# Four aggregates of a graph layer, projected in the edge stage before they are stored, and a node stage that only adds the projected row

### Which function is being tuned?

```python
# layer 0: N = 50000 nodes, E = 50000 edges sorted by dst, D = 128; h = relu(layernorm(x))
ea = edge_attr @ W_ee + b_ee
m = concatenate([h[dst], h[src], ea]) @ W_pre + b_pre
cnt = segment_sum(1, dst);  deg = maximum(cnt, 1)
mean = segment_sum(m, dst) / deg
std = sqrt(relu(segment_sum(m * m, dst) / deg - mean * mean) + EPS)
mx = where(cnt > 0, segment_max(m, dst), 0);  mn = the same with min
agg = concatenate([mean, mx, mn, std])                      # 4 * D columns
avg_log = mean(log(cnt + 1));  s_log = log(deg + 1)
scaled = concatenate([agg, agg * (s_log / avg_log), agg * (avg_log / s_log)])
x = x + (concatenate([h, scaled]) @ W_post + b_post) @ W_lin + b_lin
# then three more graph layers (attention, GCN, three hops of LightGCN), which the change leaves alone
```

### Which lines change?

The edge stage now runs the four-way projection itself. It multiplies the running sums by the inverse of the running edge count, makes variance and root there, multiplies mean, max, min and std (still channels by edges, so no turning back) by `w_agg`, mixes the three scalings, adds the bias and stores one row of 128 values for an edge in place of 512. Edge attributes are turned two groups ahead of the messages, and a column of ones in them carries `c_pre`. The setup makes the running counts, their inverses and logarithms for every edge, and the row that a node without edges reads. The node stage turns h0, multiplies it by `w_node` (512 columns: the self part, and W_a through the mean, max and min blocks of `w_agg` in three scalings), copies three of the four parts out scaled by per-node factors, one [128, 128] tile at a time, and adds them to x and the gathered row.

```diff
         b0_tab = dram("b0_tab", (NPAD, D))
-        e0_tab = dram("e0_tab", (NPAD + 1, 4 * D))
+        e0_tab = dram("e0_tab", (NPAD + 1, D))
...
                     sp.dma_start(node_row[:, :], node_tab.rearrange("g o -> o g")).then_inc(stored, 16)
-                    sp.wait_ge(stored, 128)
+                    sp.wait_ge(inv_made, 1)
+                    sp.dma_start(inv_tab, edge_inv[:, :]).then_inc(stored, 16)
+                    sp.wait_ge(none_made, 1)
+                    sp.dma_start(e0_tab[ZERO_ROW:ZERO_ROW + 1, :], none_row[:, :]).then_inc(stored, 16)
+                    sp.wait_ge(stored, 160)
...
+                    v.tensor_tensor_scan(run_len[:, :], kept8[:, :], units[:, :], 0.0, ALU.mult, ALU.add)
+                    link(v.tensor_tensor_scan(unbroken[:, :], kept8[:, :], units[:, :], 1.0, ALU.mult, ALU.mult))
...
+                    def add_bias(g, u, r):
+                        drained(pool, res_out, u, r)
+                        pool.sem_inc(sent, 1)
+                        ready(pool, mixed, g, TPG)
+                        pool.sem_inc(sent, 1)
+                        pool.tensor_tensor(res[:, u], mixed_rows[:, u], row_bc(c_post[:, :]), ALU.add).then_inc(res_there, 1)
+                    unrolled(gather, (3, add_bias))
...
+                        freed(sp, mean_sqs, g)
+                        t = inv_tab[g:g + 1, :] if isinstance(g, int) else inv_tab[bass.ds(g, 1), :]
+                        sp.dma_start(inv[:, u, :], t.to_broadcast([P, ROWS])).then_inc(inv_in[u], 16)
...
-                    def turn_back(g, u, r):
-                        for q in range(4):
-                            pe.wait_ge(scanned[q], g + 2)
-                            passed(pe, taken[q], g)
-                            for k in range(TPG):
-                                ins = pe.transpose(pr[q][:, k * P:(k + 1) * P], run[q][:, u, k * P:(k + 1) * P],
-                                                   ident[:, :])
-                            ins.then_inc(back[q], 1)
-                    pipeline(pe, (1, messages), (0, turn_ea), (2, turn_back))
+                    def project(g, u, r):
+                        ready(pe, means, g)
+                        pe.wait_ge(scanned[3], g + 2)
+                        pe.wait_ge(scanned[2], g + 2)
+                        ready(pe, std_there, g)
+                        for k in range(TPG):
+                            if not (isinstance(g, int) and g == 0):
+                                pe.wait_ge(mixed, g * TPG + (k + 1 - TPG))
+                            for q, tile in enumerate((mean, run[3], run[2], std)):
+                                ins = pe.matmul(py[k][:, :], tile[:, u, k * P:(k + 1) * P],
+                                                w_agg[:, q, :, :].rearrange("p j n -> p (j n)"), start=(q == 0), stop=(q == 3))
+                            ins.then_inc(prod, 1)
+                    pipeline(pe, (2, messages), (0, turn_ea), (4, project))
...
-                    pipeline(v, (1, scans))
+                    def averages(g, u, r):
+                        landed(v, inv_in, u, r)
+                        v.wait_ge(scanned[0], g + 2)
+                        freed(v, squares, g)
+                        v.tensor_tensor(mean[:, u, :], run[0][:, u, :], inv[:, u, :], ALU.mult).then_inc(means, 1)
+                        v.wait_ge(scanned[1], g + 2)
+                        passed(v, var_there, g)
+                        v.tensor_tensor(mean_sq[:, :], run[1][:, u, :], inv[:, u, :], ALU.mult).then_inc(mean_sqs, 1)
+                    def variance(g, u, r):
+                        ready(v, mean_sqs, g)
+                        ready(v, squares, g)
+                        passed(v, floored, g)
+                        v.tensor_tensor(var[:, :], mean_sq[:, :], square[:, :], ALU.subtract).then_inc(var_there, 1)
+                    def mix(g, u, r):
+                        freed(v, res_there, g)
+                        for k in range(TPG):
+                            v.wait_ge(parted, g * TPG + (k + 1))
+                            v.scalar_tensor_tensor(out=mixed_rows[:, u, k, :], in0=py[k][:, 2 * D:3 * D],
+                                                   scalar=column(edge_alog, g, k), in1=part[:, u, k, :],
+                                                   op0=ALU.mult, op1=ALU.add).then_inc(added, 1)
+                        for k in range(TPG):
+                            v.wait_ge(added, g * TPG + (k + 1))
+                            v.tensor_tensor(mixed_rows[:, u, k, :], mixed_rows[:, u, k, :], py[k][:, 0:D], ALU.add)\
+                                .then_inc(mixed, 1)
+                    pipeline(v, (0, scans), (0, averages), (0, variance), (1, mix))
...
-                    def take_back(g, u, r):
-                        for q in range(4):
-                            ready(act, back[q], g)
-                            if q == 0:
-                                drained(act, res_out, u, r)
-                            act.copy(res[:, u, :, q, :], pr[q][:, :].rearrange("p (k d) -> p k d", k=TPG))\
-                                .then_inc(taken[q], 1)
+                    def deviation(g, u, r):
+                        ready(act, means, g)
+                        passed(act, var_there, g)
+                        act.activation(square[:, :], mean[:, u, :], ACT.Square).then_inc(squares, 1)
+                        ready(act, var_there, g)
+                        passed(act, std_there, g)
+                        act.activation(dev[:, :], var[:, :], ACT.Relu).then_inc(floored, 1)
+                        ready(act, floored, g)
+                        freed(act, prod, g, TPG)
+                        act.activation(std[:, u, :], dev[:, :], ACT.Sqrt, bias=eps[:, :]).then_inc(std_there, 1)
+                    def parts(g, u, r):
+                        freed(act, mixed, g, TPG)
+                        for k in range(TPG):
+                            act.wait_ge(prod, g * TPG + (k + 1))
+                            act.activation(part[:, u, k, :], py[k][:, D:2 * D], ACT.Copy, scale=column(edge_log, g, k))\
+                                .then_inc(parted, 1)
 
                     def store(g, u, r):
-                        ready(act, taken[3], g)
-                        act.dma_start(edge_rows_of(e0_tab, g), res[:, u, :, :, :].rearrange("p k q d -> p k (q d)"))\
-                            .then_inc(res_out[u], 16)
-                    pipeline(act, (1, gates), (0, take_ea), (3, store), (2, take_back))
...
+                    pipeline(act, (2, gates), (0, take_ea), (2, deviation), (3, parts), (5, store))
...
-                        pool.sem_inc(sent, 1)
-                        freed(pool, mix1, g)
-                        pool.sem_inc(sent, 1)
-                        pool.tensor_tensor(xc[:, u], x[:, u], row_bc(c_post[:, :]), ALU.add).then_inc(xc_there, 1)
-                    unrolled(gather, add_bias)
+                    unrolled(gather_steps(pool, e0_tab, agg, last_i, got, sent, lambda p, g: freed(p, summed, g)))
...
-                    def times_a(g, u, r):
+                        freed(pe, h0t_there, g)
+                        turn(pe, pt[u], h0[:, u], turned)
+                    def project(g, u, r):
                         ready(pe, h0t_there, g)
-                        passed(pe, a_biased, g)
+                        passed(pe, mix0, g)
...
+                            pe.matmul(py[:, k, :, :].rearrange("p j n -> p (j n)"), h0t[:, u, k * P:(k + 1) * P], w_node[:, :, :].rearrange("p j n -> p (j n)"),
+                                      start=True, stop=True).then_inc(prod, 1)
+                    pipeline(pe, (0, turn_h0), (1, project))
...
-                    def aggregates(g, u, r):
...
+                        v.tensor_tensor(x1[:, u], x[:, u], agg[:, u], ALU.add).then_inc(summed, 1)
+                    def mix(g, u, r):
+                        ready(v, summed, g)
+                        ready(v, parted, g, TPG)
+                        v.tensor_tensor(x1[:, u], x1[:, u], py[:, :, 0, :], ALU.add).then_inc(mix0, 1)
+                        for j, (before_, after_) in enumerate(((mix0, mix1), (mix1, mix2), (mix2, x1_there))):
+                            ready(v, before_, g)
+                            v.tensor_tensor(x1[:, u], x1[:, u], part[:, u, :, j, :], ALU.add).then_inc(after_, 1)
...
-                    pipeline(v, (2, scales), (0, aggregates), (1, mix))
+                    pipeline(v, (0, base), (1, scales), (0, mix))
...
-                        freed(act, prod, g)
-                        act.copy(h0t[:, u, :], pt[:, :]).then_inc(h0t_there, 1)
...
+                        freed(act, prod, g, TPG)
+                        act.copy(h0t[:, u, :], pt[u][:, :]).then_inc(h0t_there, 1)
+                    def parts(g, u, r):
+                        freed(act, x1_there, g)
+                        for k in range(TPG):
+                            act.wait_ge(prod, g * TPG + (k + 1))
```

(131 more changed lines are left out.)

162 lines of the change are left out of this document (51 added, 111 removed).

### What does the profiler show before the change?

How to read it: one execution, slowest core, us unless ns; L and a number is a source line. 1 busy time by engine, 2 the same in 40 slices (tenths; PEclk the granted TensorE clock), 3 DMA queues, 4 the chain that set the end, 5 groups by cost and what they waited for, 6 DMA issues and landing times. The chain is left out here.

```text
span 7184.5 us, 112197 instructions
## 1 busy us (share of the span) xinstructions
PE 5143.1 (72%) x26059; PEld 3871.1 (54%) x26060; DVE 4640.0 (65%) x13261; ACT 2856.3 (40%) x6284; POOL 3874.2 (54%) x3845
## 2 busy tenths in 40 slices
PE   4653888899999998888577677776566367466466
PEld 2442666566666666555455544444465356355455
DVE  5985777566666666333699788886289236146269
ACT  2552656333333333444466555554122123122122
POOL 0003666333333332777566577775774577676776
PEclk8886888899999999899798888888577568578578
DMA  4554666443443433344455566666488369379379
GB/s 162 172 166 72 204 202 203 157 136 129 135 134 129 138 131 109 117 120 124 122 175 174 174 205 200 204 204 187 120 235 228 99 190 288 112 205 285 105 208 262
DMA packets 1206410, 1206.94 MB, mean 168 GB/s; under 512 B 227820, under 2 KB 910596, under 8 KB 1205985
## 3 DMA queue, kind: packets, MB, share of 16 engines
q1 hardware_dynamic: 846624, 493.13, 24.5%
q0 software_dynamic: 144512, 337.01, 17.7%
q10 hardware_dynamic: 215040, 374.17, 13.9%
HBM read 647.14 MB, written 559.12 MB: 168 GB/s over the span
## 5 line engine op out<-in xcount | busy, mean ns | idle before, releaser
L1912 PE MATMUL p_acc<-p_ring,p_hot 128*128 x6272 | 1285.5, 376 | 866.9 <-ACT p_hot L1898 783.5
L1912 PEld LDWEIGHTS p_acc<-p_ring,p_hot 128*128 128x128 f32 x6272 | 1153.0, 263 | 1000.1 <-issue 988.6
L1882 POOL DMA_INDIRECT p_ring<-z_tab,r_src_i x1176 | 1123.8, 956 | 516.4 <-issue 336.4
L1898 ACT CAST p_hot<-m_s 128x512 f32<-128x512 uint8 x784 | 481.5, 618 | 1677.2 <-POOLq L1888 1466.7
L1213 PE MATMUL n_py<-r_w_agg,n_aggt 128*128 128x384 f32 x3136 | 1077.7, 487 | 1.1 <-DVE n_x L1268 1.1
L1213 PEld LDWEIGHTS n_py<-r_w_agg,n_aggt 128*128 128x128 f32 x3136 | 567.4, 191 | 312.7 <-ACT n_aggt L1298 1.3
L1157 POOL TENSOR_TENSOR n_xc<-n_x,r_c_post 128x512 f32<-128x512 f32 x98 | 125.1, 1277 | 896.7 <-DVE n_x L1256 896.6
L425 ACT ACTIVATE n_h<-n_x,n_ln_shift,n_ln_scale 128x128 f32<-128x128 f32 x1176 | 484.1, 482 | 220.5 <-DVE n_ln_shift L418 220.5
L447 POOL DMA_INDIRECT e_rows<-b_tab,r_src_i x392 | 424.5, 1083 | 244.0 <-issue 137.7
L1359 POOL DMA_INDIRECT dn_tab<-m_dlog,r_first_i x392 | 421.6, 1076 | 177.3 <-issue 114.2
L447 POOL DMA_INDIRECT e_rows<-m_tab,r_src_i x392 | 374.6, 956 | 249.9 <-ACT e_scaled L1584 124.7
(11 more groups left out here) (308 smaller groups left out, 11324.0 us busy)
## 6 DMA issues: line engine op xcount, KB each, us to landing
e_tab<-e_res ACTq DMA_DIRECT2D x98, 1024.0 KB
e_tab<-e_res ACTq DMA_DIRECT2D x98, 776.0 KB
z_tab<-p_z SPq DMA_DIRECT2D x294, 256.0 KB
h_tab<-n_h ACTq DMA_DIRECT2D x196, 256.0 KB, 3.6
n_h<-h_tab SPq DMA_DIRECT2D x196, 256.0 KB
y_tab<-p_total SPq DMA_DIRECT2D x196, 256.0 KB
p_y<-y_tab SPq DMA_DIRECT2D x196, 256.0 KB
n_x<-in_x SPq DMA_DIRECT2D x194, 256.0 KB
```

The source lines that it names most:

```text
L1882: pool.indirect_dma_start(out=self.ring[:, slot * D:(slot + 1) * D], out_offset=None, in_=self.table[:, :], in_offset=bass.IndirectOffsetO ...
L1898: act.copy(self.hot[:, t % TPG, :], s8[:, t, :]).then_inc(self.hot_there, 1)
L1912: ins = pe.matmul(self.acc[:, bass.ds(node * D, D)], self.hot[:, t % TPG, k * P:(k + 1) * P], self.ring[:, bass.ds(at[s] * D, D)], start=F ...
```

### How long did it take before?

| | before |
|---|---|
| median of 3 runs | 7192.64 us |
| profiled execution: time | 7186.24 us |
| profiled execution: span | 7184.5 us |
| PE (TensorE) busy | 5143.1 us, 72% |
| DVE (VectorE) busy | 4640.0 us, 65% |
| ACT (ScalarE) busy | 2856.3 us, 40% |
| POOL (GpSimd) busy | 3874.2 us, 54% |
| mean granted TensorE clock | 0.837 |

### What was expected?

The prediction took ScalarE to bound the node stage and VectorE, with waits for ScalarE, the edge stage: 7192.6 - 700 + 565 + 10 = 7070 us, range 6930 to 7230 us.

### Did it help?

New time over old: 1.154, so slower.

The changed kernel takes 8300.85 us (median; 8290.16 to 8306.69), against 7191.16 us for the kernel before in the same comparison. The ratio is 1.154, 95% interval 1.152 to 1.156: 1110 us slower, where 120 us faster was forecast.

What follows compares the result with a forecast made beforehand.

Steps and rivals of the forecast that it cites:

- a node stage 700 us shorter: Node stage: with TensorE's 384-column products moved out, ScalarE bounds it at about 8.8 us a group, 860 us in all.
- an edge stage 565 us longer: Edge stage: VectorE's work plus waits for ScalarE take it from 639 us to 1215 us, 565 us more.
- a setup 10 us longer: Setup before the edge stage: the longer setup adds some 10 us.
- about 12.4 us a group: Edge stage after the change: VectorE's 9.2 us plus waits for ScalarE, 1215 us in all.
- 16 to a group at 0.34 us: Node stage before: 384-column products on TensorE, 696.2 us of a 1000 us window, said to bind that stage.
- 9.2, 1.35, 0.4 and about 1 us: Edge stage, per group: VectorE's work, ScalarE's relu and root, its first part, and the late start of the next scans.
- 8.8 forecast: Node stage, us a group: ScalarE's copies 4.7, normalisations 1.65, turning copy 0.6, root and stores 1.0, VectorE round trip 0.8.
- the 0.39 us counted: Node stage: time for each of twelve scaled copies on ScalarE, 4.7 us a group together.
- The rival named in the prediction: Edge stage: ScalarE's function-table loads or VectorE-ScalarE waits add 2.5 us a group, 245 us, kernel 7300 us; slower given 0.17.

### Why was the prediction wrong?

The prediction summed a node stage 700 us shorter, an edge stage 565 us longer and a setup 10 us longer, and came to 7070 us. The kernel took 8300.85 us.

**The main cause, which the prediction had nowhere.** A loop through the program orders of four engines closes once in every group of the edge stage. SyncE lists the load of the edge attributes behind the load of the inverse counts, and this one waits for the averages of the group two back. TensorE lists the turning of those attributes, wanted only two turns later, ahead of the projection. ScalarE lists the gates and squares that the next scans need behind the scaled copies of the projection, VectorE lists the mix ahead of those scans, and the scans come ahead of the next averages. So 6.0 us of scans and averages, 3.8 us of issue and landing, 12.7 us of turning and products and 3.1 us of last copy, gates and squares follow one another: 25.6 us in one group of the trace, 25.4 us on average. With nothing changed but the load of the inverse counts issued two turns later, the stage took 14.0 us a group and the kernel 7189.93 us; with nothing changed but the turning put after the projection on TensorE, 13.8 us and 7173.61 us. From the first scan to the last the stage took 2465.7 us with the loop and 1355.3 us without it: 1110 us, the whole of the measured slowdown. The step that failed is the sum "about 12.4 us a group" for the edge stage: it followed VectorE and ScalarE alone and gave TensorE and SyncE no place, as if their work hid behind the others' whatever the order it stood in. Measured: 25.4 us a group.

**The second miss, a term of the sum.** TensorE's own time in the edge stage was left out, and the figure that would have warned of it was misread: "16 to a group at 0.34 us". In the kernel before, a window of 1000 us in the node stage had 2028 records in 63 groups, 32 to a group, since each 384-column product leaves two records; 696.2 / 63 = 11.05 us a group was there to be read. Moved to the edge stage, the products take 10.3 us at the full clock, and with 2.7 us of messages and the turning they fill 13.49 us of every 13.8. Without the loop TensorE therefore sets the pace: 14.0 us against the forecast of 12.4, and the stage is 716 us longer than before (1355.3 against 639.4 us) and not 565. With 12 of the 16 products left out as well it ran at 11.3 us, at the pace of VectorE and ScalarE that the prediction followed; the 12.4 us was too high for these, and its own parts (9.2, 1.35, 0.4 and about 1 us) add up to 12.0.

**What held, and what held by luck.** The node stage took 8.5 us a group against 8.8 forecast, and became 709 us shorter against 700. But the prediction had ScalarE's own work set that pace, and ScalarE worked only 573.66 us of the stage's 895, 5.9 us a group; in a window of 600 us (70 groups) it waited 198.3 us for TensorE and VectorE, 2.8 us a group. Its [128, 128] scaled copies took 0.386 us as records but 0.28 us net (six in 1.70 us), less than the 0.39 us counted, and the waits, 1.3 us a group of them before those copies, took up the rest. TensorE in turn waited 161.8 us in that window for the loads of the rows that it turns. That the two errors nearly cancel is luck; which chain sets the 8.5 us was not tested. The setup grew by 10.4 us against 10.

**The rival named in the prediction** had the slower kernel at 7300 us through function-table loads or 2.5 us a group of waits between VectorE and ScalarE. The kernel was slower, but not by that path: root follows relu with no gap of that size in the trace of the changed kernel (0.63 and 0.72 us, 0.12 us apart), and the loop ran through SyncE, TensorE and ScalarE.

**What the change is worth in itself.** Without the loop the kernel ties with the one before (ratio 1.000, interval 0.9988 to 1.0012): 709 us gained in the node stage nearly pay for 716 us in the edge stage and 10 us of setup, and the later stages are 17 us shorter, for a reason that no run shows. The products were not saved, only moved; 50000 edges fill as many groups of 512 as 50000 nodes do.

### What carries over to other kernels?

When a stage is rebuilt, write down each engine's program order, DMA queues included, and follow one group around it: an operation that is needed late but listed early, behind a load that is itself listed behind a wait, ties otherwise independent groups together. Work that moves keeps its price: count the records per group of the busiest engine in the old stage and add them to that engine in the new one before asking which engine bounds it. When all engines idle at once, the largest wait on the page need not be the cause (here the landing of a store did end it, but the store was issued late by the same loop). Follow one period and split it at each hand-over.

### What did the runs show of the hardware?

A 384-column float32 product on TensorE left two records and took 0.64 us in all at a granted clock of 1.00, the 2.4 GHz level (four products in 2.58 us, from 2026.53 to 2029.11 below). After the 10 us in which TensorE had only waited, the first products of each group ran slower. The timeline of the changed kernel (start, duration, engine, line, operation), and its view by windows (length; busy us and records of TensorE, weight loads, VectorE, ScalarE and GpSimd; granted clock; DMA share; GB/s):

```profile
2022.22 1.64 PE L1160 MATMUL e_py<-r_w_agg,e_mean 128*128 128x384 f32 x2
...
2023.65 2.39 PE L1160 MATMUL e_py<-r_w_agg,e_run 128*128 128x384 f32 x4
...
2025.88 0.81 PE L1160 MATMUL e_py<-r_w_agg,e_std 128*128 128x384 f32 x2
...
2026.53 0.81 PE L1160 MATMUL e_py<-r_w_agg,e_mean 128*128 128x384 f32 x2
...
2029.11 0.81 PE L1160 MATMUL e_py<-r_w_agg,e_mean 128*128 128x384 f32 x2
```

```profile
2011.80:2022.20 10.40, 0.41 (x1) 0.14 (x1) 6.69 (x7) 1.98 (x4) 6.47 (x5) 0.67 0.23 52
2022.20:2025.90 3.70, 3.68 (x7) 2.05 (x8) 0.00 (x0) 0.00 (x0) 0.00 (x0) 0.55 0.00 0
2025.90:2030.70 4.80, 4.80 (x16) 2.83 (x15) 0.70 (x2) 0.73 (x2) 0.00 (x0) 1.00 0.00 0
```

The first three products (one of the mean, two of running values) took 3.66 us (2022.22 to 2025.88) in place of 1.93, while the clock was 0.55, nearly all at the 1.2 GHz level. From the start of the projection to the start of the messages behind it, 93 groups of the changed kernel took 12.5 us on average, and 93 groups of the kernel with the load of the inverse counts issued two turns later took 10.6 us. So about 1.9 us a group, an estimated 185 us of the 1110, came from the low clock that the loop's idle time brought with it. With that load issued two turns later the clock was 1.00 over a whole group of 13.8 us. The Trainium skill, "TensorE: Matmul & The Clock Gate", section "Part 1: The HAM clock gate (the "warmup" mystery)", says that an idle TensorE falls to 1.2 GHz and returns to 2.4 GHz once it is busy; the trace agrees, with 0.55 after the wait and 1.00 behind it.
